# A two-layer graph network on one core: weights of the types by a block matrix, dense steps dealt anew, output stage by TensorE accumulation

**Trace summary.** The page is one execution under the profiler, slowest core; times in us unless marked ns, Lnnn a source line. Parts: engine busy times, 40 slices in busy tenths (PEclk is TensorE's granted clock), DMA queues, the critical chain, the costliest instruction groups (busy, mean ns, idle before and its releaser), DMA issues. The chain is left out here.

```text
span 1599.3 us, 19571 instructions
## 1 busy us (share of the span) xinstructions
PE 1160.9 (73%) x5406; PEld 751.1 (47%) x5406; DVE 1076.2 (67%) x2679; ACT 726.6 (45%) x1994; POOL 847.5 (53%) x802
## 2 busy tenths in 40 slices
PE   0159988088988943999999799999999888423331
PEld 0035555055655432556666556666555766312220
DVE  5968886044644431899999666666665577679995
ACT  0014655046744341677777733333333677403332
POOL 2777787733777777777000377700000477505665
PEclk9969999589999975999999799999999898655555
DMA  6165886244675441688886322222222233102221
GB/s 149 46 188 151 164 166 163 70 124 141 174 214 175 146 122 34 193 230 234 225 224 179 103 72 72 70 62 65 60 65 52 82 109 91 59 7 61 83 80 48
DMA packets 187680, 190.02 MB, mean 119 GB/s; under 512 B 27013, under 2 KB 148111, under 8 KB 187446
## 3 DMA queue, kind: packets, MB, share of 16 engines
q1 hardware_dynamic: 158262, 164.54, 36.6%
q0 software_dynamic: 25184, 21.18, 5.4%
q10 hardware_dynamic: 4128, 3.07, 0.9%
HBM read 141.53 MB, written 64.86 MB: 129 GB/s over the span
## 5 line engine op out<-in xcount | busy, mean ns | idle before, releaser
L489 POOL DMA_INDIRECT G<-l_d,slot_i x98 | 101.7, 1038 | 249.7 <-issue 249.7
L1126 DVE TENSOR_TENSOR CBM<-CBM,EW 128x2048 f32<-128x2048 f32 (+1 forms) x50 | 112.5, 2251 | 143.2 <-ACT EW L841 132.6
L489 POOL DMA_INDIRECT G<-y_d,slot_i x98 | 105.4, 1076 | 167.2 <-issue 167.2
L788 ACT ACTIVATE m<-BK 128x3 f32<-128x3 f32 x131 | 22.3, 170 | 354.8 <-PE BK L599 354.3
L670 PE MATMUL BK<-CBM,V 128*128 128x512 f32 (+1 forms) x400 | 183.4, 602 | 0.0
L662 PE MATMUL BK<-CBM,V 128*128 128x512 f32 (+1 forms) x400 | 172.3, 583 | 0.0
L594 PEld LDWEIGHTS BK<-KC,pT 128*128 128x128 f32 x782 | 109.8, 202 | 108.0 <-issue 106.5
L544 POOL DMA_INDIRECT out<-CBM,lead_i x98 | 96.8, 988 | 104.6 <-ACT CBM L940 81.5
L594 PE MATMUL BK<-KC,pT 128*128 128x129 f32 x782 | 119.4, 291 | 43.8 <-DVE Z L1103 42.7
L489 POOL DMA_INDIRECT G<-in_x,src_i x98 | 107.2, 1094 | 69.5 <-ACT V L904 38.9
L1085 DVE TENSOR_TENSOR var<-BK,m 128x3 f32<-128x3 f32 x131 | 20.7, 158 | 181.9 <-ACT m L788 181.3
(11 more groups left out here) (285 smaller groups left out, 2691.9 us busy)
## 6 DMA issues: line engine op xcount, KB each, us to landing
CBM<-cb_d SPq DMA_DIRECT2D x48, 1024.0 KB, 7.6
XB<-in_x SPq DMA_DIRECT2D x130, 192.0 KB
out<-Z SPq DMA_DIRECT2D x130, 192.0 KB
xs_d<-G SPq DMA_DIRECT2D x24, 256.0 KB, 7.3
hT_d<-EW SPq DMA_DIRECT2D x24, 256.0 KB, 2.4
h_d<-EW SPq DMA_DIRECT2D x24, 256.0 KB, 3.4
EW<-hT_d SPq DMA_DIRECT2D x24, 256.0 KB, 3.9
EW<-xs_d SPq DMA_DIRECT2D x24, 256.0 KB, 7.8
```

The source lines that it names most:

```text
L489: g_.indirect_dma_start(out=to[:, t, :], out_offset=None, in_=table, in_offset=bass.IndirectOffsetOnAxis(ap=idx[:, t:t + 1], axis=0), boun ...
L1126: nc.vector.tensor_tensor(cb, cb, bc_mid(XT[n % 2][:, 0:c], B), ALU.mult).then_inc(coefs_applied, 1)
```

**Old kernel.**

- time, median of 3: 1604.17 us
- profiled execution, its own time / its span: 1601.12 / 1599.3 us
- granted TensorE clock, mean: 0.872
- PE busy: 1160.9 us, 73%
- DVE busy: 1076.2 us, 67%
- ACT busy: 726.6 us, 45%
- POOL busy: 847.5 us, 53%

**Task.**

```python
def block0(x):                                 # L0, two layers, 4 bases
    h = x @ W_emb + b_emb
    for l in range(2):
        W = einsum('rb,bdf->rdf', w_coe[l], bases[l])
        msg = einsum('nd,rdf->rnf', h, W)[etype, src] * norm
        h = segment_sum(msg, dst, N) + h @ self_loop[l]
        h = relu(batch_norm(h))
    return h
def block1(x):                                 # L1
    W = einsum('rb,bio->rio', comp, basis)     # 8 types out of 20 bases
    h = x @ root + bias1 + sum_r mean_over_type_r_edges(x[src]) @ W[r]
    xl = (h @ gat_w).reshape(N, 4, 32)
    alpha = softmax over the edges into a node, and its own loop, of
            leaky_relu(a_src[s] + a_dst[d])    # per head; edges with src == dst masked
    return segment_sum(xl[s] * alpha, d) + gat_bias
x = layernorm(x + block0(x))
x = layernorm(x + block1(x))
```

**Modification.** The weights of the types: the 20 bases are loaded as an `[80, 4096]` block, `comp` as a block-diagonal `[32, 80]` matrix, and eight matmuls in the set-up form all types, which go through `wr_d` in DRAM to the layout needed; the buffers lie behind group 12 in `XD` and behind group 14 in `G`, and "relations" runs at step 2 with one dense step behind it instead of 14 at step 14. Dense steps by item, before and after: layer 0's steps 42 and 42, "relations" 14 and 1, before layer 1 2 and 24, in layer 1 28 and 21, before layer 2 2 and 2, in layer 2 18 and 14, among the scores the rest (31 and 33). The node part of the attention runs among the scores. The output loop no longer scales and adds on VectorE: the weights of an edge already hold the reciprocal, by one more reverse scan with its carry, and TensorE adds edge rows, own rows and residual in PSUM, from which statistics and normalised rows are taken.

```diff
+        PART = 4
+        IP = P // PART
+        LATE = 4 * (HALF - 3)
+        RELW, BT_cols = XD[:, LATE * D:(LATE + 2 * R) * D], XD[:, (LATE + 2 * R) * D:(LATE + 2 * R + IP) * D]
+        Wr, WrT = RELW[:, 0:R * D], RELW[:, R * D:2 * R * D]
+        BT = BT_cols[0:PART * NB, :]
+        SR_f, CT_f, CB_f = places(G[:, 4 * HALF * D:], P, [IP * D, PART * R, PART * NB])
+        SR, CT, CB = SR_f[0:PART * R, :], CT_f[0:PART * NB, :], CB_f[0:PART * R, :]
+        LATE_END = LATE + 2 * R + IP
...
                 if l:
-                    items.append(("between", l, 0, take(DENSE["between"])))
+                    items.append(("between", l, 0, take(DENSE["between"][l])))
                 for s in range(-1, NG[l] + (2 if l == 1 else 1)):
-                    if l == 0 and s == HALF - 1:
+                    if l == 0 and s == 2:
                         items.append(("relations", l, s, take(DENSE["relations"])))
                     n = DENSE[l](s)
...
-        DENSE = {0: lambda s: 2 if s < HALF - 1 else 1, "relations": 14, "between": 2, 1: lambda s: 1, 2: lambda s: int(s % 3 != 0)}
+        DENSE = {0: lambda s: 2 if s < HALF - 1 else 1, "relations": 1, "between": (0, 24, 2), 1: lambda s: int(s % 4 != 0), 2: lambda s: int(s % 2 != 0)}
...
-            (cut(bass_, D), basis.rearrange("b i o -> i b o")),
-            (cmpb, bcast(comp.rearrange("r b -> (r b)"))),
...
+            sp.wait_ge(parts_taken, 9)
+            sp.dma_start(wr_d, SR).then_inc(parts_stored, 16)
+            sp.wait_ge(parts_stored, 16)
+            for j in range(PART):
+                sp.dma_start(cut(Wr[j * IP:(j + 1) * IP, :], D), wr_d[j * R:(j + 1) * R, :].rearrange("r (i o) -> i r o", o=D)
+                             ).then_inc(parts_moved, 16)
...
-            for g in range(HALF - 3, HALF):
-                first_gathers(g)
-            g_.wait_ge(relation_done, 2)
-            for g in range(HALF, NG[0]):
+            g_.wait_ge(relation_done, 3)
+            for g in range(HALF - 3, NG[0]):
...
+            pe.wait_ge(bases_loaded, 2 * PART * 16)
+            nc.tensor.transpose(BK[4][0:PART * NB, 0:PART * R], CB, ident[0:PART * R, 0:PART * R]).then_inc(bases_combined, 1)
+            pe.wait_ge(parts_taken, 1)
+            for q in range(8):
+                if q >= 4:
+                    pe.wait_ge(parts_taken, q - 2)
+                nc.tensor.matmul(BK[1 + q % 4][0:PART * R, :], CT, BT[:, q * 512:(q + 1) * 512], start=True, stop=True).then_inc(bases_combined, 1)
+            pe.wait_ge(parts_taken, 9)
...
+                if kind == "scores" and s == 2:
+                    pe.wait_ge(attention_dve, 1)
+                    pe.wait_ge(back_taken, FIRST[3])
+                    for k in range(2):
+                        for h in range(H):
+                            last = nc.tensor.transpose(BK[k][0:T, h * P:(h + 1) * P], VAL[:, (k * H + h) * T:(k * H + h + 1) * T], ident[:, :])
+                    nc.tensor.transpose(BK[3][0:T, 0:P], repm[:, :], ident[:, :])
+                    nc.tensor.transpose(BK[3][0:T, P:P + T], mk_in[:, :], ident[0:T, 0:T])
+                    nc.tensor.transpose(BK[3][0:T, P + T:P + 2 * T], mk_out[:, :], ident[0:T, 0:T]).then_inc(node_parts, 1)
+                if kind == "scores" and s == 4:
+                    pe.wait_ge(node_ends, 1)
+                    nc.tensor.matmul(BK[2][0:T, 0:2 * H], mk_out[:, :], CE[:, :], start=True, stop=True).then_inc(node_parts, 1)
...
-            pe.wait_ge(attention_act, 4)
-            for g in range(-1, NG[3] + 1):
+            for g in range(-2, NG[3]):
+                if g + 2 < NG[3]:
+                    n, t0, w, c = group(3, g + 2)
+                    pe.wait_ge(weighted, g + 3)
+                    if g >= 0:
+                        pe.wait_ge(sums_ready, n - 1)
+                    for t in range(w):
+                        o = slice(t * P, (t + 1) * P)
+                        nc.tensor.matmul(BK[g % 2][:, o], XT[g % 2][:, o], ident[:, :], start=True, stop=False)
+                        last = nc.tensor.matmul(BK[g % 2][:, o], HT[g % 2][:, o], ident[:, :], start=False, stop=True)
+                    last.then_inc(weightedT, 1)
                 if 0 <= g + 1 < NG[3]:
                     n, t0, w, c = group(3, g + 1)
-                    pe.wait_ge(weighted, g + 2)
+                    k = (g + 1) % 2
                     if g >= 1:
-                        pe.wait_ge(sums_ready, n - 1)
+                        pe.wait_ge(final_rows, g)
+                    nc.tensor.matmul(BK[2 + k][:, 0:c], ident[:, :], XD[:, t0 * D:t0 * D + c], start=True, stop=False)
+                    pe.wait_ge(sums_ready, n + 1)
                     for t in range(w):
-                        last = nc.tensor.transpose(BK[(g + 1) % 2][:, t * P:(t + 1) * P], XT[(g + 1) % 2][:, t * P:(t + 1) * P], ident[:, :])
-                    last.then_inc(weightedT, 1)
-                    pe.wait_ge(sums_ready, n + 1)
-                    if g >= 1:
-                        pe.wait_ge(blended, g)
-                    for t in range(w):
-                        last = nc.tensor.transpose(BK[2 + (g + 1) % 2][:, t * P:(t + 1) * P], SUM[n % 2][:, t * P:(t + 1) * P], ident[:, :])
+                        o = slice(t * P, (t + 1) * P)
+                        last = nc.tensor.matmul(BK[2 + k][:, o], SUM[n % 2][:, o], ident[:, :], start=False, stop=(t == w - 1))
                     last.then_inc(sums_back, 1)
...
+            act.wait_ge(bases_combined, 1)
+            nc.scalar.copy(CT, BK[4][0:PART * NB, 0:PART * R]).then_inc(parts_taken, 1)
+            for q in range(8):
+                act.wait_ge(bases_combined, q + 2)
+                nc.scalar.copy(SR[:, q * 512:(q + 1) * 512], BK[1 + q % 4][0:PART * R, :]).then_inc(parts_taken, 1)
...
-                    i, w = (g - 1) % 2 * 4, GRP[3][g - 1][1]
+                    j, (_, w) = g - 1, GRP[3][g - 1]
+                    i = j % 2 * 4
                     act.wait_ge(final_shift, g)
+                    if j >= 4:
+                        act.wait_ge(scattered[j % 4], sum(GRP[3][k][1] for k in range(j % 4, j, 4)) * 16)
                     for t in range(w):
-                        a = OT[(g - 1) % 4][:, t * D:(t + 1) * D]
-                        last = nc.scalar.activation(a, a, ACT.Identity, bias=nb[:, i + t:i + t + 1], scale=rs[:, i + t:i + t + 1])
+                        o = slice(t * D, (t + 1) * D)
+                        last = nc.scalar.activation(OT[j % 4][:, o], BK[2 + j % 2][:, o], ACT.Identity,
+                                                    bias=nb[:, i + t:i + t + 1], scale=rs[:, i + t:i + t + 1])
                     last.then_inc(final_rows, 1)
...
-            def relation_term(b):
-                term = cut(Wr if b == 0 else WrT, D)
-                cmp3 = cmpb.rearrange("p (r b) -> p r b", b=NB)
-                nc.vector.tensor_tensor(term, bc_mid(bass_[:, b * D:(b + 1) * D], R), bc_in(cmp3[:, :, b], D),
-                                        ALU.mult).then_inc(relation_terms, 1)
-                v.wait_ge(relation_terms, max(2 * b, 1))
-                if b:
-                    nc.vector.tensor_tensor(Wr, Wr, WrT, ALU.add).then_inc(relation_terms, 1)
-                    v.wait_ge(relation_terms, 2 * b + 1)
+            hT3 = lambda a: a.rearrange("p (h t) -> p h t", t=T)
+            pen_f, pen_b, repT = F3[:, 0:P], F3[:, P:2 * P], F3[:, 2 * P:3 * P]
+            def node_scores(part):
+                own_score, node_score = VAL[:, H * T:2 * H * T], VAL[:, 0:H * T]
+                if part == 0:
+                    v.wait_ge(back_taken, FIRST[3])
+                    link(nc.vector.tensor_tensor(hT3(own_score), hT3(ADS[:, 0:H * T]), bc_in(C8[:, 0:H], T), ALU.subtract))
+                    link(nc.vector.tensor_tensor(hT3(node_score), hT3(ADS[:, H * T:2 * H * T]), bc_in(C8[:, H:2 * H], T), ALU.subtract))
+                    link(nc.vector.scalar_tensor_tensor(out=own_score, in0=own_score, scalar=SLOPE, in1=own_score, op0=ALU.mult, op1=ALU.max))
+                    nc.vector.tensor_tensor(hT3(VAL), hT3(VAL), bc_mid(repm[:, :], 2 * H), ALU.mult).then_inc(attention_dve, 1)
...
+                elif part == 1:
+                    v.wait_ge(node_parts, 1)
+                    nc.vector.tensor_copy(repT, BK[3][0:T, 0:P])
+                    for k in range(2):
+                        nc.vector.tensor_scalar(PN[k], BK[3][0:T, P + k * T:P + (k + 1) * T], 1.0, -NEG, ALU.subtract, ALU.mult)
+                    for k, a in enumerate((BA, SF)):
+                        for h in range(H):
+                            o = slice(h * P, (h + 1) * P)
+                            last = nc.vector.tensor_tensor_scan(a[:, o][:, ::-1], fn[:, ::-1], BK[k][0:T, o][:, ::-1], 0.0, ALU.mult, ALU.add)
+                    link(last)
+                    nc.vector.tensor_copy(CE[:, 0:H], cut(BA, P)[:, :, 0])
+                    nc.vector.tensor_copy(CE[:, H:2 * H], cut(SF, P)[:, :, 0]).then_inc(node_ends, 1)
```

(153 more changed lines are left out.)

4 lines of the change are left out of this document (removed).

**Forecast.** Limits: TensorE ahead of layer 1 once GpSimd's wait goes, VectorE and TensorE in layer 1, TensorE in layer 2, GpSimd's scatters in the output loop; 1604 − 30 − 20 − 13 + 3 − 5 − 19 = 1520 us, between 1492 and 1550.

**Effect.** The edit saved 4.4% of the run time.

The kernel took 1532.96 us (median of 4 runs, 1530.31 to 1535.86) against 1604.22; the ratio is 0.9555, 95% interval 0.9530 to 0.9579. The profiled execution took 1530.31 us with a span of 1528.2; mean granted clock 0.933, PE busy 1212.3 us (79%), DVE 978.6 (64%), ACT 727.7 (48%), POOL 856.2 (56%). TensorE has 51 us more work than before and VectorE 98 us less.

What follows compares the result with a forecast made beforehand.

Steps and rivals of the forecast that it cites:

- 30: Up to layer 1: without GpSimd's 38.88 us wait, the first product comes at about 590 against 622, 30 us won.
- 20: Layer 1: seven dense steps fewer, at about 3 us each, give 20 us.
- 13: Layer 2: four dense steps fewer, at about 3 us each, give 13 us.
- the 3 lost among the scores: Scores: two more dense steps and the node half of the attention fit under the gathers, costing 3 us.
- the attention's 5: Attention behind the scores: about 5 us of gain kept, a new reverse scan eating part of what moves out.
- the output loop's 19: Output loop: GpSimd's 98 groups of scatters take 126 us against about 144, so 18 to 20 us won.
- the 3.3 that the prediction counted: TensorE's block ahead of layer 1: 18 transposes, six dense steps, ran in 20 us, so 24 take about 81.
- The old step of 6.04 us: Output loop before the change: 6.04 us a group, all VectorE.
- 4.2: Output loop: three passes of 0.69 us leave VectorE, so it needs about 4.2 us a group.
- TensorE's 4.2 us a group: Output loop: twelve short matmuls and a wide one, some 4.2 us at the half clock, just under GpSimd's 5.15.

**Why the prediction was right, and where it was not.**

**The time and the main cause.** Forecast were 1520 us, with 1492 to 1550 as the range; measured 1532.96. The main cause of the 71 us is that GpSimd's row of indirect transfers no longer stands still. In the kernel before it waited 38.9 us in layer 0 for ScalarE's copy of the types' weights. With nothing changed but the place of the item that makes these weights and carries 14 dense steps (step 10 of layer 0 in place of 14), the kernel before fell from 1602.9 to 1568.9 us, 34.0 of the 71. The block matrix was not needed for that. The second cause is the dealing: the changed kernel with the old dealing took 1554.7 us, so the new one is worth 21.8. Between those two kernels lie 14.2 us, 14.5 in their profiled executions: the output loop (143.2 us from first to last scatter, then 127.3) gives 15.9 and the attention 4.5, less 5.0 for a first gather of layer 1 at 592.3 and not at 587.3, and less 0.9 among the scores.

**The terms of the sum.** By GpSimd's first gather of each stage, 30 became 27.4 up to layer 1, 20 became 8.2 in layer 1, 13 became 13.9 in layer 2, the 3 lost among the scores became 1.0 won, the attention's 5 stayed 5.0, and the output loop's 19 became 15.5. That is 71.0 in place of 84. The largest miss is layer 1; the others (2.6 and 3.5 too much, 0.9 and 4.0 too little) nearly cancel, and that is luck.

**The stretch up to layer 1: the wait right, the rest in part.** The prediction said that without the wait TensorE becomes the limit, that its block of 24 dense steps ends at about 590, and that the first product of layer 1 comes there and not at 622, 30 us earlier. Measured were 608.3 and 627.5, so by that mark 19.2 were won. TensorE's block did set the first group: it ended at 606, 14 us after the first gather was issued, and no transpose behind it waited for a gather. One dense step in it took 3.53 us and not the 3.3 that the prediction counted (18 transposes in 20 us). But most of this delay was made up by the fifth product, which came 25.8 us earlier than before (668.6 and 642.8). The distance from the first gather to that product is 48.0 and 48.3 us in the two kernels with two dense steps in front of layer 1 and no wait in layer 0 (weights moved alone; old dealing), and 50.8 in the changed one, so the block costs 2.5 to 2.8 us. With 8 of its 24 steps moved into TensorE's idle stretch the first product came 5 us earlier, but then TensorE waited for gathers and ran at a granted clock of 0.50, and the time stayed at 1531.9. So neither engine alone is the limit there: GpSimd's row sets the least, and the block adds a little to it. What turned 38.9 into 27.4 at the first gather lies in GpSimd's own row: it started 4.6 us later and reached the slots' scatters 7.1 us late, and from the last of these to layer 1 the row without its wait took 280.1 us against 275.2 (314.1 less 38.9), the gathers between 312 and 460 us being slower by some 75 ns each.

**The late start, which was left out of the sum.** In the set-up the bases now come in four loads of 20 partitions each in place of one of 128, with four of the coefficients, and the edge lists, on which the first gather hangs, landed 4.6 us later. With the bases' loads issued only after the edge lists had landed, the first gather came at 29.7 us in place of 38.0 and the kernel took 1523.5 us in place of 1533.0. The gain at layer 1's first gather was then 36.2 and not 27.4. So a loss that the sum left out hid in a term that came near 30 by luck. That the new form of the loads made the start later than before is argued from the two traces (the DMA engines were 95% busy between 10 and 20 us, 87% before); the old form was not put back alone. It was to be seen: the diff moves these loads, and GpSimd's start stands in the trace of before as a wait for them (27.9 us idle until VectorE has the edge lists).

**Layer 1: seven dense steps fewer, priced at about 3 us each, 20 us.** Here the sum was mis-sized. The stage gave 8.2 us between the traces of before and after, and 7.6 us against the old dealing, 1.1 us a step. Behind the fifth product it gave 10.1 (232.4 and 222.3 us to the first gather of layer 2), 1.4 us a step; the block of 24 in front took 2.5 of it back. One step without and one with a dense step, in VectorE's timeline of the changed kernel (start of the product of each group):

```profile
652.94 2.29 DVE L1173 TENSOR_TENSOR CBM<-CBM,EW 128x2048 f32<-128x2048 f32 x1
...
661.64 2.30 DVE L1173 TENSOR_TENSOR CBM<-CBM,EW 128x2048 f32<-128x2048 f32 x1 [1.10 <-DMA CBM<-cb_d]
...
671.79 2.29 DVE L1173 TENSOR_TENSOR CBM<-CBM,EW 128x2048 f32<-128x2048 f32 x1 [0.25 <-ACT EW L883]
```

With a dense step a group takes 10.15 us, without one 8.70, of which 1.10 is a new wait for the coefficients' load. Behind the fifth group there are five without, of 8.3 to 8.9 us, and all others take 9.9 to 10.5, so a step is worth 1.2 to 1.9 us here. VectorE's share of a dense step is 2.25 us (663.86 to 666.11 in the same timeline); it does not come back whole, since in all five VectorE then waits 0.7 to 1.3 us for the load. Both engines being over 90% busy did not mean that a removed piece gives its full length of either.

**Layer 2: four steps fewer, 13 us.** The stage gave 13.9 us between the traces, 13.4 against the old dealing, 3.4 us a step. Here one engine, TensorE at 96% of the whole stage, sets the pace alone, and the pace of dense steps in a block (3.53 us from one to the next) is the right price.

**Scores and attention.** Forecast were 3 us lost among the scores and 5 won behind them. The gathers took 128.7 us in place of 129.7, so two more dense steps and the node half cost nothing under them, and the attention gave 5.0.

**Output loop: GpSimd's scatters become the limit, 126 us, 18 to 20 won.** The mechanism was right. With a quarter of the scatters left out the loop fell from 127.8 to 94.0 us, and GpSimd still issued without a break, one scatter every 1.29 us. It took 127.8 and not 126, since the mean scatter takes 1012 ns in place of 988, and 143.3 before and not 144, so 15.5 us were won. The old step of 6.04 us was not all VectorE, as the prediction had it: VectorE was busy 132.3 of 144 us, 5.5 a group. In the new loop it was busy 3.5 a group (83.1 of 127.8 us) and not 4.2. TensorE's 4.2 us a group, priced at the half clock, became 3.5 (85.1 of 127.8), since the clock rose (below).

**What to carry to other kernels.**

Follow one engine's row of transfers through the whole program before pricing anything else. A wait in such a row cost nearly its length here (38.9 us of wait, 34.0 of time), and moving the item that ended it was enough. Beside such a row, work that another engine finishes sooner gives little: eight dense steps out of the way gave 5 us at the first product and nothing at the fifth. Do not take equal distances in two kernels for an equal cause; look at what each product waits for, and at the clock. Where two engines are both near full, price a removed piece by the step with it and the step without it, not by the busy share. And in a set-up look at which load the first long row hangs on, and issue the large loads that nobody needs yet only behind it.

**What the runs showed of the hardware.**

- Loads from two engines' queues compete. With 1.3 MB of bases in flight on ScalarE's queue the edge lists on SyncE's landed at about 31.7 us, and the DMA engines were 95% busy between 10 and 20 us; with the bases held back until the edge lists had landed, these came at 23.4 us, with 51%. The Trainium skill says the same (DMA: Bandwidth & Descriptors, "Issuing engines are not separate DMA queues"): DMAs of scalar, sync and gpsimd "will ultimately run on the same 16 DMA engines and interleave with each other". The runs agree, and add the price here: 8.3 us at the first gather, 7.7 in the span, 9.5 in the medians of the time.
- TensorE's granted clock rose in the output loop, where the kernel gave it more to do. In the output loop it was busy 41.6 of 144 us before, at a granted clock of 0.50 (1.2 GHz) throughout; after, windows of the changed kernel read:

```profile
1350.00:1375.00 25.00, 2.96 (x14) 2.49 (x15) 19.47 (x38) 3.31 (x5) 0.00 (x0) 0.50 0.00 0
1375.00:1400.00 25.00, 24.51 (x163) 21.22 (x163) 21.64 (x68) 7.06 (x21) 8.86 (x9) 0.92 0.28 80
1400.00:1425.00 25.00, 24.65 (x170) 20.30 (x169) 24.55 (x83) 10.14 (x30) 18.90 (x21) 1.00 0.34 102
...
1475.00:1500.00 25.00, 11.89 (x72) 9.40 (x70) 11.43 (x50) 7.98 (x24) 19.21 (x20) 0.84 0.14 46
```

  The columns are window, length, busy us of PE, PEld, DVE, ACT and POOL, granted clock, DMA share and GB/s. The clock goes from 0.50 to 1.00 (2.4 GHz) within the first 50 us of the loop. In its first part, with four output buffers free, all engines run ahead; in the last of these windows TensorE is busy 11.9 of 25 us, and the clock is 0.84. The other way round, a TensorE that had sat idle for 20.5 us ahead of layer 1, with eight dense steps moved away, worked at 0.50 between 600 and 605 us, where the changed kernel had 1.00, and after a further wait of 4.1 us eight products 128x512 took 4.39 us at a clock of 0.66, where they take 3.60 at 1.00.
- An indirect gather of GpSimd is not of fixed length. Between 312 and 460 us the mean one took 1155 ns (rows) and 1119 ns (leading rows) in the changed kernel, 1172 and 1113 with the moved item alone, and 1089 and 1036 before, when the row stood still in that stretch for 38.9 us. What makes some of them longer was not tried.
